# Four more weight tiles made during Wo and the first norm, in one block with the cross product

## The diff under test

- Attention and cross product are one block. Four tiles (numbers 34 to 37) are made during the Wo product; the cross product makes two (38 and 39), so 40 of 66 are made ahead of the FFN.
- The ring has 20 slots. The four new ones are the space of the keys, kT, which are dead after the last scores. In the FFN the buffer of reloaded tiles has 7 slots for 11, and there are 2 scale buffers for 3.
- The column sums of the quantised context are taken during the last attention turns and no longer between the Wo products.
- The first norm and the quantisation are one scale and shift, applied by ACT to the raw sum, in halves; rounding and clipping on DVE, transposes and their copies are in halves as well. POOL adds the row, column and residual terms to one tile, `base`, while PE multiplies, and DVE then adds the product in halves.
- POOL makes one pass less for each context tile.
- In the FFN, the first gate product starts ahead of the low-rank one, down products are interleaved by three for four, and the places of the ReLU, product and copy in the order of ACT and DVE are new.

The diff, cut to its core:

```diff
-RING = 16
+HOME = 16
+EXTRA = 4
+RING = HOME + EXTRA
 A_TILES = 24
 B_TILES = 10
+O_TILES = 4
 X_TILES = 2
-EARLY = A_TILES + B_TILES + X_TILES
-LATE = 11
+EARLY = A_TILES + B_TILES + O_TILES + X_TILES
+LATE = 7
...
-SCALES = 3
+SCALES = 2
...
+EXTRA_FROM = SPILL + HOME
+def slot_of(p):
+    if p < EXTRA_FROM:
+        return p % HOME
+    return HOME + p - EXTRA_FROM if p < SPILL + RING else slot_of(p - RING)
...
-        if 0 <= p - RING < SPILL:
-            dve.wait_ge(self.spill_stored[p - RING], 16)
-        elif p - RING >= SPILL:
+        if HOME <= p < EXTRA_FROM:
+            dve.wait_ge(self.spill_stored[p - HOME], 16)
+        elif p >= SPILL + RING:
             dve.wait_ge(self.weight_used, p - RING - SPILL + 1)
         dve.wait_ge(self.a_added, p + 1)
         dve.wait_ge(self.b_ready, p + 1)
-        self.nc.vector.tensor_tensor(self.ring[:, p % RING], self.term_b[:], total, ALU.add).then_inc(self.b_added, 1)
+        self.nc.vector.tensor_tensor(self.ring[:, slot_of(p)], self.term_b[:], total, ALU.add).then_inc(self.b_added, 1)
...
+        ctx_q = sb("ctx_q", [P, KT, D], BF16)
...
+        col_term, xq, base, sunk = ctx_raw[:, 0], v[:, 0], v[:, 1], v[:, 2]
+        acc = ctx.enter_context(nc.psum_tensor("o_acc", [P, 2, BANK], F32))
+        with nc.psum_tensor("out_ps", [P, BANK], F32) as out_bank, nc.psum_tensor("turned", [P, ST, T], F32) as turned:
+            out_ps = out_bank[:, 0:T]
+        q_turned = [ctx.enter_context(nc.psum_tensor(f"q_turned{i}", [P, KT, T], BF16)) for i in range(2)]
...
-            for i in range(WO, KT):
-                load_wo(i)
-            for p in range(p, A_TILES + B_TILES):
-                deq.feed(sp, p)
-            sp.wait_ge(x_landed, 16)
+            for i in range(O_TILES + X_TILES):
+                deq.feed(sp, p + i)
+                for i in range(WO + 2 * i, min(WO + 2 * i + 2, KT)):
+                    load_wo(i)
...
-            def round_ctx(i):
-                pool.wait_ge(ctx_clamped, i + 1)
+            def center_ctx(i):
+                pool.wait_ge(ctx_rounded, i + 1)
                 t = ctx_raw[:, i % 2]
-                nc.gpsimd.tensor_scalar(t, t, 1.0, ROUND, ALU.mult, ALU.add).then_inc(ctx_rounded, 1)
-                pool.wait_ge(ctx_rounded, i + 1)
-                nc.gpsimd.tensor_scalar(ctx_q[:, i], t, 1.0, -(ROUND + QMID), ALU.mult, ALU.add).then_inc(ctx_done, 1)
+                nc.gpsimd.tensor_scalar(ctx_q[:, i], t, ROUND + 255.0, -(ROUND + QMID), ALU.min, ALU.add
+                                        ).then_inc(ctx_done, 1)
             pool.wait_ge(qc_step, 1)
             scale_ctx(0)
             for i in range(B_TILES):
+                deq.on_gpsimd(pool, A_TILES + i, A_TILES + i + 1)
+                if i < KT:
+                    center_ctx(i)
                 if i + 1 < KT:
                     scale_ctx(i + 1)
-                deq.on_gpsimd(pool, A_TILES + i, A_TILES + i + 1)
-                if i < KT:
-                    round_ctx(i)
+            p = A_TILES + B_TILES
+            deq.on_gpsimd(pool, p, p + O_TILES)
+            pool.wait_ge(x_ready, 1)
+            pool.wait_ge(col_ready, 2)
+            nc.gpsimd.tensor_tensor(base, col_term, x1[:], ALU.add).then_inc(base_step, 1)
+            pool.wait_ge(row_ready, 1)
+            pool.wait_ge(base_step, 1)
+            nc.gpsimd.tensor_scalar(base, base, row_term, 0.0, ALU.add, ALU.add).then_inc(base_step, 1)
+            deq.on_gpsimd(pool, p + O_TILES, EARLY)
...
+                pe.wait_ge(ones_set, 1)
+                pe.wait_ge(exp_done, HEADS - 1 + n)
                 for kt in range(KT):
-                    last = nc.tensor.matmul(col_ps, ones, ctx_q[:, kt, n * BANK:(n + 1) * BANK],
+                    last = nc.tensor.matmul(acc[:, n], ones, ctx_q[:, kt, n * BANK:(n + 1) * BANK],
                                             start=kt == 0, stop=kt == KT - 1)
                 last.then_inc(col_done, 1)
...
+                if i - HEADS in (1, 2):
+                    column_sums(i - HEADS - 1)
+            pe.wait_ge(col_ready, 2)
             for p in range(PAIRS):
                 project(p)
-                if p in (3, PAIRS - 1):
-                    column_sums(p == PAIRS - 1)
+            pe.wait_ge(turned_copied, HEADS)
+            for n in range(2):
+                pe.wait_ge(q_done, n + 1)
+                for kt in range(n * KT // 2, (n + 1) * KT // 2):
+                    last = nc.tensor.transpose(q_turned[n][:, kt], q1[:, kt * P:(kt + 1) * P], ident_b[:])
+                last.then_inc(q_turned_done, 1)
+            pe.wait_ge(x_added, 2)
+            for kt in range(KT):
+                pe.wait_ge(q_copied, kt // (KT // 2) + 1)
+                for n in range(2):
+                    last = nc.tensor.matmul(acc[:, n], q1T[:, kt], ctx_q[:, kt, n * BANK:(n + 1) * BANK],
+                                            start=kt == 0, stop=kt == KT - 1)
+                    if kt == KT - 1:
+                        last.then_inc(acc_done, 1)
...
+            act.wait_ge(inv_done, 1)
+            nc.scalar.activation(unused, row_sum[:, 0:1], ACT.Sqrt)
+            for stage in range(HEADS_END, WO_END + 1):
+                deq.term(act, stage)
+            ln1.root(act)
+            act.wait_ge(rate_step, 3)
+            act.wait_ge(o_done, PAIRS)
+            for n in range(2):
+                nc.scalar.activation(half(xq, n), half(x1, n), ACT.Identity, scale=q_scale, bias=q_shift
+                                     ).then_inc(scaled, 1)
+            deq.term(act, WO_END + 1)
+            act.wait_ge(q_done, 2)
+            nc.scalar.activation(sunk, q1[:], ACT.Copy, accum_out=q_sum).then_inc(q_summed, 1)
+            for stage in range(WO_END + 2, EARLY * STAGES):
+                deq.term(act, stage)
+            ln2.root(act)
...
-            def clamp(i):
+            def round_ctx(i):
                 dve.wait_ge(ctx_scaled, i + 1)
                 t = ctx_raw[:, i % 2]
-                nc.vector.tensor_scalar(t, t, 0.0, 255.0, ALU.max, ALU.min).then_inc(ctx_clamped, 1)
+                nc.vector.tensor_scalar(t, t, ROUND, ROUND, ALU.add, ALU.max).then_inc(ctx_rounded, 1)
             def column_term(n):
                 dve.wait_ge(col_done, n + 1)
-                nc.vector.tensor_scalar(col_term[:, n * BANK:(n + 1) * BANK], col_ps, qc[:, 6:7], None, ALU.mult
+                nc.vector.tensor_scalar(half(col_term, n), acc[:, n], qc[:, 6:7], qc[:, 8:9], ALU.mult, ALU.mult
...
+                if i - HEADS in (2, 3):
+                    column_term(i - HEADS - 2)
                 for stage in stages_at(i):
                     deq.step(dve, stage)
+            dve.wait_ge(score_done, HEADS)
+            for stage in range(HEADS_END, WO_END):
+                deq.step(dve, stage)
+            dve.wait_ge(x_landed, 16)
+            dve.wait_ge(o_done, PAIRS)
...
+                nc.vector.tensor_tensor(half(x1, n), half(x1, n), acc[:, n], ALU.add).then_inc(x_added, 1)
                 dve.wait_ge(x_added, n + 1)
                 last = ln1.half(x1, n)
...
+            ln1.rate(dve, last)
+            nc.vector.tensor_tensor(q_scale, ln1.rstd[:, 2:3], qc[:, 4:5], ALU.mult).then_inc(rate_step, 1)
+            dve.wait_ge(rate_step, 1)
+            nc.vector.tensor_tensor(shift_part, ln1.mv[:, 0:1], q_scale, ALU.mult).then_inc(rate_step, 1)
+            dve.wait_ge(rate_step, 2)
+            nc.vector.tensor_tensor(q_shift, qc[:, 1:2], shift_part, ALU.subtract).then_inc(rate_step, 1)
+            for n in range(2):
+                dve.wait_ge(scaled, n + 1)
+                nc.vector.tensor_scalar(half(xq, n), half(xq, n), ROUND, ROUND, ALU.add, ALU.max).then_inc(rounded, 1)
+                dve.wait_ge(rounded, n + 1)
+                nc.vector.tensor_scalar(half(q1, n), half(xq, n), ROUND + 255.0, -(ROUND + QMID), ALU.min, ALU.add
+                                        ).then_inc(q_done, 1)
+            dve.wait_ge(scaled, 2)
+            ln1.apply(x1[:], x1[:]).then_inc(x_ready, 1)
+            for n in range(2):
+                dve.wait_ge(q_turned_done, n + 1)
+                part = slice(n * KT // 2, (n + 1) * KT // 2)
+                nc.vector.tensor_copy(q1T[:, part], q_turned[n][:, part]).then_inc(q_copied, 1)
+            deq.step(dve, WO_END)
+            dve.wait_ge(q_summed, 1)
+            dve.wait_ge(qc_step, 5)
+            nc.vector.tensor_scalar(row_term, q_sum, mid_sum, qc[:, 9:10], ALU.add, ALU.mult).then_inc(row_ready, 1)
+            for stage in range(WO_END + 1, EARLY * STAGES - 1):
...
+            dve.wait_ge(base_step, 2)
             for n in range(2):
+                dve.wait_ge(acc_done, n + 1)
+                nc.vector.scalar_tensor_tensor(out=half(x1, n), in0=acc[:, n], scalar=qc[:, 8:9], in1=half(base, n),
+                                               op0=ALU.mult, op1=ALU.add).then_inc(y_added, 1)
+                dve.wait_ge(y_added, n + 1)
                 last = ln2.half(x1, n)
```

(150 more changed lines are left out.)

30 lines of the change are left out of this document (11 added, 19 removed).

## What the kernel has to compute

```python
# fake_quant(x, s, z): q = clip(round(x / s + z), 0, 255); return (q - z) * s
# dequant4(codes, absmax): NF4[codes] * absmax, one absmax for each block of 64
def attn(h):                                    # 16 heads of 64, rotary, causal
    q, k, v = rotary(h @ Wq), rotary(h @ Wk), h @ Wv
    return softmax(mask(q @ k.T) / sqrt(64)) @ v @ Wo
def cross(x1, x2):
    return fake_quant(x1, x1_scale, x1_zp) @ fake_quant(x2, x2_scale, x2_zp)
def ffn(x1):                                    # 1024 -> 2752 -> 1024, codes are 4 bit in int32
    y1 = x1 @ dequant4(g_codes, g_absmax).T + x1 @ g_lora_a @ g_lora_b
    y2 = x1 @ dequant4(u_codes, u_absmax).T + x1 @ u_lora_a @ u_lora_b
    x3 = relu(y1) * y2
    return x3 @ dequant4(d_codes, d_absmax).T + x3 @ d_lora_a @ d_lora_b
x = layernorm(x + attn(x))
x = layernorm(x + cross(x, ctx_4096))
x = layernorm(x + ffn(x))
```

## The kernel as it stood

| | us |
|---|---|
| time, median of 3 runs | 471.92 (470.46 to 472.93) |
| the profiled execution | 473.71 |
| its span, slowest core (core 3) | 471.7 |
| PE busy | 378.4 (80%) |
| ACT busy | 313.7 (67%) |
| DVE busy | 298.1 (63%) |
| POOL busy | 276.2 (59%) |
| DMA, mean rate | 192 GB/s |

### Profiler output for the unedited kernel

How to read it: one execution, slowest core, us unless ns; L and a number is a source line. 1 busy time by engine, 2 the same in 40 slices (tenths; PEclk the granted TensorE clock), 3 DMA queues, 4 the chain that set the end, 5 groups by cost and what they waited for, 6 DMA issues and landing times. The chain is left out here.

```text
span 471.7 us, 4346 instructions; the slowest of 8 cores (464.5 to 471.7 us)
## 1 busy us (share of the span) xinstructions
PE 378.4 (80%) x1222; PEld 210.1 (45%) x1222; DVE 298.1 (63%) x366; ACT 313.7 (67%) x342; POOL 276.2 (59%) x167
## 2 busy tenths in 40 slices
PE   1999699599999797977569633799995969769993
PEld 0447245488788244544354212434342424335641
DVE  0276998997466596666692368397787878672003
ACT  0649768973889676555580192799999999991000
POOL 1256666865478366666694032199888889894000
PEclk9999899979999675577869957799998898899997
DMA  7999999899996452223345210958865444426201
GB/s 196 342 332 338 310 349 311 235 307 343 313 296 195 159 218 91 90 89 111 137 155 174 98 41 12 268 180 290 290 216 167 151 144 126 152 73 227 103 1 44
DMA packets 28600, 90.51 MB, mean 192 GB/s; under 512 B 4160, under 2 KB 5568, under 8 KB 28512
## 3 DMA queue, kind: packets, MB, share of 16 engines
q1 hardware_dynamic: 28576, 90.23, 58.6%
HBM read 76.58 MB, written 11.01 MB: 186 GB/s over the span
## 5 line engine op out<-in xcount | busy, mean ns | idle before, releaser
L257 POOL TENSOR_TENSOR ring<-ring,scale_rows 128x1024 f32<-128x1024 f32 x66 | 171.4, 2597 | 80.7 <-DVE ring L237 79.0
L237 DVE TENSOR_TENSOR ring<-term_b,sum 128x1024 f32<-128x1024 f32 x66 | 80.6, 1222 | 42.9 <-ACT term_b L178 32.1
L228 DVE SCALAR_TENSOR_TENSOR sum<-term_a,sum 128x1024 f32<-128x1024 f32 x66 | 80.5, 1220 | 41.3 <-ACT term_a L178 23.2
L245 POOL TENSOR_SCALAR sum<-code 128x1024 f32<-128x1024 int32 x66 | 73.0, 1105 | 43.6 <-DMA code<-in_codes 17.5
L178 ACT ACTIVATE bent<-code,slope_bias 128x1024 f32<-128x1024 int32 x66 | 75.3, 1141 | 27.8 <-DMA code<-in_codes 25.6
L985 PE MATMUL gu<-ring,x2T 128*128 128x512 f32 (+1 forms) x192 | 82.3, 578 | 11.3 <-POOL ring L257 7.8
L178 ACT ACTIVATE term_a<-bent,slope_bias 128x1024 f32<-128x1024 f32 x66 | 73.0, 1106 | 8.7 <-DVE sum L228 8.7
L214 DVE TENSOR_SCALAR clamp_a<-code 128x1024 f32<-128x1024 int32 x66 | 62.0, 940 | 23.1 <-DMA code<-in_codes 22.7
L178 ACT ACTIVATE bent<-bent,slope_bias 128x1024 f32<-128x1024 f32 x66 | 75.1, 1138 | 0.0
L178 ACT ACTIVATE term_b<-clamp_a,slope_bias 128x1024 f32<-128x1024 f32 x66 | 72.8, 1103 | 1.9 <-DVE ring L237 1.9
L416 PE MATMUL qkv_acc<-x_all,w_qkv_slots 128*128 128x512 f32 x128 | 59.5, 628 | 14.0 <-DMA x_all<-in_xT 9.7
(11 more groups left out here) (107 smaller groups left out, 339.4 us busy)
## 6 DMA issues: line engine op xcount, KB each, us to landing
code<-in_codes SPq DMA_DIRECT2D x66, 512.0 KB, 5.0
w_qkv_slots<-in_w_qkv SPq DMA_DIRECT2D x24, 512.0 KB, 13.0
spill<-ring SPq DMA_DIRECT2D x20, 512.0 KB, 12.6
late<-spill SPq DMA_DIRECT2D x20, 512.0 KB, 5.7
ctx_raw<-in_ctx SPq DMA_DIRECT2D x8, 512.0 KB, 3.4
wo_slots<-in_w_o SPq DMA_DIRECT2D x8, 512.0 KB, 5.2
scale_rows<-in_scales SPq DMA_DIRECT2D x10, 256.0 KB, 4.6
x_all<-in_xT SPq DMA_DIRECT2D x4, 512.0 KB, 11.5
```

Source lines behind the costliest of these rows:

```text
L228: self.nc.vector.scalar_tensor_tensor(out=total, in0=self.term_a[:], scalar=OFFSET, in1=total, op0=ALU.add, op1=ALU.add).then_inc(self.a_a ...
L237: self.nc.vector.tensor_tensor(self.ring[:, p % RING], self.term_b[:], total, ALU.add).then_inc(self.b_added, 1)
L245: self.nc.gpsimd.tensor_scalar(self.sum[:, slot], src, CLAMP_B[1], CLAMP_B[0], ALU.min, ALU.max).then_inc(self.clamp_b_ready, 1)
L257: self.nc.gpsimd.tensor_tensor(slot, slot, rows, ALU.mult).then_inc(self.weight_ready, 1)
```

## Forecast, written ahead of the run

The prediction took ACT to set the pace where the FFN makes its tiles, and PE to be the busy engine during Wo. Its sum: 471.9 - 16.6 - 3 + 2.5 - 5 = about 450 us, range 443 to 461 in 8 cases of 10.

## On the chip

New time over old: 0.9897, so faster.

The changed kernel takes 467.59 us (median of 20 runs) beside 472.25 us for the kernel before (20 runs): ratio 0.9897, 95% interval 0.9878 to 0.9916, or 4.9 us less. The ratio is of the fast runs alone, while the medians hold a few slower ones of both kernels. Forecast were 450 us, range 443 to 461.

What follows compares the result with a forecast made beforehand.

Steps and rivals of the forecast that it cites:

- Four tiles less on ACT, -16.6 us: FFN: four tiles move from here, where ACT sets the pace, to the Wo product, taking 16.6 us off.
- the first ring slot 3 us sooner: FFN start: DVE's 8.62 us wait for the first slot ends some 3 us sooner, gate product going ahead of low-rank.
- The Wo stage still ends near 266, unless the column sums delay it: Front: Wo and its wait, ending at 266.85 before, stay near 266 unless column sums in the last attention turns delay them.
- 24.6 us from the residual add to the FFN, less 5: Residual add to the FFN's first transpose: halves, scale and shift on the raw sum, one DVE pass less save 5 us.
- waits for POOL's base tile: Between residual add and FFN: waits that would lose some of the 5 us saved there; no size given.
- Behind the last tile about three more down products, +2.5 us: FFN's end: about three more down products are left for PE behind the last tile, adding 2.5 us.
- The way to the other side: Wo, norm and cross product stretch beyond the FFN's gain, FFN bound by PE: about 476 us; slower by over 0.5%: 0.06.

## Looking back

### Why the prediction was wrong

The kernel got 4.9 us faster (472.25 to 467.59 us) and not 22. Below, a run with an edit is compared by ratio to the kernel before, which took 475.31 to 476.04 us in the rounds of those runs, and such a difference is uncertain by about 2 us.

The main cause: short steps that PE or the next phase needs stood behind work on tiles in the order of ACT, DVE and POOL, and the sum had no term for these waits. Making the FFN's tiles became 19.7 us shorter, as forecast. But what follows it became 8.2 us longer (2.5 forecast), and the front, all up to the FFN's first transpose, became 6.2 us longer (5 shorter forecast). Of the 17 us between forecast and trace, 8.3 lie between the residual add (of x and the Wo product) and the FFN, 5.7 in the tail behind the last tiles, and 3.0 up to the residual add. With the last ReLU alone put four stages sooner in ACT's order (a stage is half a tile; 47 for 51), the kernel took 462.22 us, 7.8 us less by ratio than as changed.

- **"Four tiles less on ACT, -16.6 us", and the first ring slot 3 us sooner: the sum was right, by luck in its parts.** From the FFN's first transpose to the ring write of tile 61 the trace has 100.0 us for 119.8, 19.7 less beside 19.6 forecast. The first ring write came 5.1 us sooner (7.1 us behind the transpose for 12.15) and not 3; the rest became 14.6 us shorter (93.0 for 107.6) and not 16.6, as a tile took 4.43 us on average for 4.30. Without the four tiles, and with the small steps at their old places, the kernel took 15.3 us more, while the front from the first Wo product on was about 1 us shorter (46.3 and 47.5 us, medians of eight cores). They are made almost for nothing while Wo is multiplied.
- **"The Wo stage still ends near 266, unless the column sums delay it": the clause came true, by 3 us.** The residual add stands at 269.82 for 266.85. From the ring write of tile 31 to the first Wo product it is 16.1 us (233.46 to 249.52) and was 8.9 (237.62 to 246.50); 4.2 of these 7.2 us had been made up by tile 31. The column sums take PE 3.59 and 1.90 us there. And the Wo stage is no shorter without them (20.30 us to the residual add, 20.35 before): PE now waits 4.8 us for Wo's tiles to land, and waited 0.5 us. That the sums had filled such waits fits this, but the order in which Wo's tiles are loaded changed too and no run put either back, so it is argued and not shown.
- **"24.6 us from the residual add to the FFN, less 5": failed, 27.9 us.** The prediction named "waits for POOL's base tile" and gave them no size, and had no wait at the end of the block. The adds behind the cross product waited 4.0 us (288.46 for 284.44): POOL's pass over `base` took 3.70 us and held a clamp and a sum of tile 39 behind it. As multiply and add the pass took 1.12 us and the stretch became 2.25 us shorter; the kernel took 468.87 us, 1.7 us less by ratio, within the uncertainty. And the end of the block waited 3.9 us behind the norm (293.79 to 297.70) for the last tile's write on DVE (1.22 us) and scaling on POOL (2.34 us). With the write ahead of the adds the stretch was 2.3 us shorter in the trace, while the time, 469.44 us or 0.9 us less by ratio, doesn't tell it from zero. With both edits (and the ReLU's and the context pass's, in one run) the stretch is 23.3 us, 1.3 less than before and not 5: the adds still wait 3.1 us (276.45 to 279.57) behind work on tile 39. What the halves and the scale and shift on the raw sum are worth by themselves, no run shows.
- **"Behind the last tile about three more down products, +2.5 us": the term was mis-sized, +8.2 us.** The last ReLU was put four stages, or two tiles, behind where ACT could have run it: its input was ready at 405.94 and it ran at 414.00. PE stood idle for 3.54 us, and then multiplied at a granted clock of 0.58, so that 16 products took 6.34 us for 3.72 before. With the ReLU four stages sooner this tail took 54.7 us for 61.2 (53.0 before); the 1.7 us left over may be the added down products.
- **The way to the other side**, that a stretched front eats the gain, came half true: it stretched by 6.2 us, but mostly by the order of the work and by the form of POOL's pass over `base`, and hardly by the four tiles; nor was the FFN bound by PE while it made tiles (the gain of 19.7 us came), only in its tail.

**A gain outside the sum.** The forecast had no term for attention, though the change takes one POOL pass away for each context tile. Two heads took 10.9 us before (193.46 to 226.24 for six heads) and 10.23 us as changed. With POOL's centring of the context written as multiply and add for minimum and add (upper clip left out), alone, the pass took 1.10 us for 3.68, two heads 8.6 us, and the kernel 461.80 us, 8.3 us less by ratio. This is a gain forgone and no term that the forecast had counted. With all four edits the kernel took 449.27 us, 20.4 us less by ratio. That this is near the forecast's 450 us doesn't bear the forecast out, as 8.3 of these 20.4 us come from attention.

The Trainium skill states in "SBUF — State Buffer", section "Who interferes with whom", that `tensor_scalar` on DVE can enter a two-port mode and then contend with GpSimd, and in "SBUF: two separate sides" that such an instruction and one of GpSimd's share a port pair as an exclusive lock, held for the whole instruction. The trace agrees for one pair: DVE's scaling of 512 columns, 0.49 us when undisturbed, took 1.82 us from 204.88 and ended at 206.70, 0.29 us behind POOL's tile pass (204.07 to 206.41). It differs for the slow pass: DVE's clamp, 0.68 us alone, started 0.12 us behind it, took 1.52 us and ended 2.04 us ahead of it; beside the 1.10 us form of the pass it took 1.53 us. There the measurement decides: DVE was not held for the length of the slow pass.

### What to carry to other kernels

Price a pass by its pair of operations from a row that has that pair; where the profile has none, a pass of the same shape is no price. When work moves to an earlier phase, every hand-placed step in the later one has to be placed anew; here one that PE waited for cost its wait of 3.54 us and then 2.7 us at a lower clock. At the end of a block, look for what stands behind the value that the next block needs: a barrier waits for all of it.

### What the runs showed of the hardware

- POOL's `tensor_scalar` on 128x1024 depends on its pair of operations: minimum and maximum 1.04 us (int32 input), multiply and add 1.10 us (bf16 output) and 1.12 us (f32), but minimum and add 3.68 us and add and add 3.70 us. Two runs changed the pair, with its scalars, and nothing else; in one of them the scalar that comes from a tile moved from the first operation to the second. The Trainium skill's "GPSIMD Engine Reference", section 4.1 "Engine selection", has GpSimd's one-input operations at roughly line rate. The trace shows no such rate for the last two, which take 3.3 times as long as the others.
- A pause of 3.54 us on PE was followed by 6.3 us at a granted clock of 0.58, mostly the level of 1.2 GHz (1.00, the full 2.4 GHz, without the pause, on another core): the 16 products behind it cost 2.7 us more, nearly as much as the pause. In the kernel without the four tiles one core paused for 3.16 us ahead of the same products, and they took 3.72 us as before; so not every pause of about this length costs as much.
